# Row loads moved to the adjacency queue, adjacency tiles loaded in quarters, and gathered rows scaled by ScalarE during the stream

## The edit

Each adj tile is loaded by four DMAs of a quarter of the columns. `load_rows` moves from GpSimd's queue to SyncE's, which carries adj, behind tiles 15, 22, 40 and 56. While the stream runs (steps below 64) ScalarE scales the gathered rows, slot by slot, with a Copy whose scale is the exponent; behind the stream VectorE does it as before. VectorE makes the scores of a step before it closes the tiles of the step before; `l_sum` gets four columns, and ScalarE waits for a close four tiles back instead of two. Records are loaded one step ahead instead of two, ScalarE's table set is loaded at its start, and the tables `STEP` (at which step a tile is scored) and `BEHIND` (behind which gather a row is scattered) have new values.

```diff
--- before.py
+++ after.py
@@ -57,6 +57,9 @@
 HUB_KEEP = 400
 GSTEP = 32
 BUFS = 4
+CHUNKS = 4
+
+LOADS = [15, 22, 40, 56]
 RECORDS = 8
 RESULTS = 8
 
@@ -103,12 +106,12 @@
 
 
 
-STEP = [18, 19, 20, 20, 21, 21, 22, 22, 23, 23, 24, 24, 25, 25, 26, 26, 39, 43, 45, 47, 48, 50, 52, 53, 54, 56,
-    57, 58, 59, 60, 61, 64, 65, 66, 67, 68, 69, 70, 71, 72, 73, 74, 75, 75, 76, 76, 77, 78, 79, 80, 81, 82,
-    83, 84, 85, 86, 87, 87, 88, 88, 89, 89, 90]
-BEHIND = [5, 6, 8, 8, 10, 10, 12, 12, 16, 16, 16, 16, 16, 16, 16, 16, 20, 21, 23, 24, 25, 26, 27, 28, 29, 30, 31,
-    32, 33, 34, 35, 36, 37, 38, 39, 40, 41, 42, 43, 44, 45, 46, 48, 48, 50, 50, 51, 52, 53, 54, 55, 56, 57,
-    58, 59, 60, 62, 62, 62, 62, 62, 62, 62]
+STEP = [19, 19, 20, 20, 21, 21, 22, 22, 23, 23, 24, 24, 25, 25, 26, 26, 39, 43, 45, 46, 47, 48, 49, 50, 51, 52,
+    52, 53, 54, 54, 55, 61, 62, 62, 63, 63, 64, 64, 65, 65, 66, 66, 67, 67, 68, 68, 69, 70, 71, 72, 73, 74,
+    75, 76, 77, 78, 78, 79, 79, 80, 80, 81, 81]
+BEHIND = [6, 6, 8, 9, 11, 11, 13, 13, 16, 16, 16, 16, 16, 16, 16, 16, 20, 21, 23, 24, 25, 26, 27, 28, 29, 31, 31,
+    32, 34, 34, 35, 36, 38, 38, 40, 40, 42, 42, 44, 44, 46, 46, 48, 48, 50, 50, 51, 52, 53, 54, 55, 56, 57,
+    58, 59, 61, 61, 62, 62, 62, 62, 62, 62]
 LAST = STEP[-1] + 2
 AT_STEP = {n: [q for q in range(NR) if STEP[q] == n] for n in range(-3, LAST + 1)}
 SCATTER_BEHIND = {n: [q for q in range(NR) if BEHIND[q] == n] for n in range(NR)}
@@ -288,7 +291,7 @@
         prob = [sb(f"prob{i}", [P, 49]) for i in range(2)]
         m_max = sb("m_max", [P, 1])
         m_neg = [sb(f"m_neg{i}", [P, 1]) for i in range(2)]
-        l_sum = [sb(f"l_sum{i}", [P, 1]) for i in range(2)]
+        l_sum = sb("l_sum", [P, BATCH])
         l_inv = sb("l_inv", [P, 1])
         t_stats = sb("t_stats", [P, 6])
         t_mv = sb("t_mv", [P, BATCH, 2])
@@ -378,20 +381,41 @@
 
         @block.sync
         def _(sp):
-            sp.dma_start(a_buf[:, 0, :], adj[STREAM[0] * P:(STREAM[0] + 1) * P, :]).then_inc(s_a[0], 16)
+            def load_tile(n):
+                for c in range(CHUNKS):
+                    cols = slice(c * (N // CHUNKS), (c + 1) * (N // CHUNKS))
+                    sp.dma_start(a_buf[:, n % 2, cols], adj[STREAM[n] * P:(STREAM[n] + 1) * P, cols]).then_inc(
+                        s_a[n % 2], 16)
+
+            def load_rows(g):
+                a, n, _ = GROUPS[g]
+                if g == 0:
+                    sp.wait_ge(s_constants, 1)
+                    for i in range(2):
+                        sp.wait_ge(s_tab[i], 16 * (BATCHES // 2))
+                elif g >= 2:
+                    sp.wait_ge(s_rec, 16 * sum(m for _, m, _ in GROUPS[:g - 1]))
+                sp.dma_start(rec[g][:, :, 0:D], x[a * P:(a + n) * P, :].rearrange(
+                    "(t p) c -> p t c", p=P)).then_inc(s_recin, 16)
+                sp.dma_start(rec[g][:, :, D:LISTS], h_table[a * P + 1:(a + n) * P + 1, :].rearrange(
+                    "(t p) c -> p t c", p=P)).then_inc(s_recin, 16)
+
+            load_tile(0)
             sp.dma_start(w0_sb[:], W0).then_inc(s_w, 16)
             sp.dma_start(w0_rhs[:, D:D + 1], a_r).then_inc(s_w, 16)
             sp.dma_start(w0_rhs[:, D + 1:D + 2], a_s).then_inc(s_w, 16)
             sp.dma_start(b0_col[:], b0.rearrange("(p a) -> p a", a=1)).then_inc(s_w, 16)
             sp.dma_start(w1_sb[:], W1).then_inc(s_w, 16)
             sp.dma_start(xs[:, :, :], x.rearrange("(t p) c -> p t c", p=P)).then_inc(s_xin, 16)
-            sp.dma_start(a_buf[:, 1, :], adj[STREAM[1] * P:(STREAM[1] + 1) * P, :]).then_inc(s_a[1], 16)
+            load_tile(1)
             sp.dma_start(b1_col[:], b1.rearrange("(p a) -> p a", a=1)).then_inc(s_b1, 16)
             sp.dma_start(b1_rep[:], b1.rearrange("(a d) -> a d", a=1).to_broadcast([P, D])).then_inc(s_b1, 16)
             sp.dma_start(hub_x[:], x[0:P, :]).then_inc(s_hin[0], 16)
             for n in range(2, T):
                 sp.wait_ge(s_packed, n - 1)
-                sp.dma_start(a_buf[:, n % 2, :], adj[STREAM[n] * P:(STREAM[n] + 1) * P, :]).then_inc(s_a[n % 2], 16)
+                load_tile(n)
+                if n in LOADS:
+                    load_rows(LOADS.index(n))
                 if n == 24:
                     sp.wait_ge(s_rTsb, 1)
                     sp.dma_start(r_row.rearrange("a (t p) -> (a t) p", p=P), r_colT[:]).then_inc(s_rrow, 16)
@@ -532,21 +556,10 @@
             pool.affine_select(out=upper, in_=upper, compare_op=ALU.is_gt, fill=0.0, base=0,
                                pattern=[[1, P]], channel_multiplier=-1).then_inc(s_c1, 1)
 
-            def load_rows(g):
-                a, n, _ = GROUPS[g]
-                pool.dma_start(rec[g][:, :, 0:D], x[a * P:(a + n) * P, :].rearrange(
-                    "(t p) c -> p t c", p=P)).then_inc(s_recin, 16)
-                pool.dma_start(rec[g][:, :, D:LISTS], h_table[a * P + 1:(a + n) * P + 1, :].rearrange(
-                    "(t p) c -> p t c", p=P)).then_inc(s_recin, 16)
-
             for b in range(BATCHES):
                 pool.wait_ge(s_row, b + 1)
                 pool.dma_start(h_table[b * BATCH * P + 1:(b + 1) * BATCH * P + 1, :].rearrange(
                     "(u p) c -> p u c", p=P), stage[b % 2][:]).then_inc(s_tab[b % 2], 16)
-            for i in range(2):
-                pool.wait_ge(s_tab[i], 16 * (BATCHES // 2))
-            pool.wait_ge(s_constants, 1)
-            load_rows(0)
             pool.wait_ge(s_neutral, 1)
             pool.dma_start(h_table[0:1, :], neutral[0:1, :]).then_inc(s_tabn, 16)
             pool.wait_ge(s_tabn, 16)
@@ -558,8 +571,6 @@
                 for i in range(n):
                     pool.indirect_dma_start(records[g], bass.IndirectOffsetOnAxis(rank[:, g, i:i + 1], 0),
                                             rec[g][:, i, :], None).then_inc(s_rec, 16)
-                if g < 3:
-                    load_rows(g + 1)
                 pool.wait_ge(s_rec, 16 * sum(m for _, m, _ in GROUPS[:g + 1]))
                 pool.dma_start(srec[g][:], records[g][:, LISTS:].rearrange("(t p) c -> p t c", p=P)).then_inc(
                     s_srec, 16)
@@ -727,10 +738,20 @@
             def exponents(q):
                 k = A_SLOTS[q] + 1
                 act.wait_ge(s_e, q + 1)
-                if q >= 2:
-                    act.wait_ge(s_att, q - 1)
+                if q >= BATCH:
+                    act.wait_ge(s_att, q - BATCH + 1)
                 act.activation(prob[q % 2][:, 0:k], e_sc[q % 2][:, 0:k], ACT.Exp, bias=m_neg[q % 2][:, 0:1],
-                               accum_out=l_sum[q % 2][:, 0:1]).then_inc(s_p, 1)
+                               accum_out=l_sum[:, q % BATCH:q % BATCH + 1]).then_inc(s_p, 1)
+
+            def scale_rows(q):
+                k = A_SLOTS[q]
+                act.wait_ge(s_p, q + 1)
+                for j in range(k):
+                    row = ring[:, A_AT[q] + j, 0:D]
+                    act.activation(row, row, ACT.Copy, scale=prob[q % 2][:, j:j + 1])
+                act.wait_ge(s_tin[q % RECORDS], 32 * (q // RECORDS) + 16)
+                own_row = trec[:, q % RECORDS, D:2 * D]
+                act.activation(own_row, own_row, ACT.Copy, scale=prob[q % 2][:, k:k + 1]).then_inc(s_scaled, 1)
 
             def tile_normalize(q):
                 c = q % BATCH
@@ -789,6 +810,7 @@
                 act.wait_ge(s_hstep[l], t * 8 + 7)
                 act.activation(hub_y[:], psV[0][:, D:2 * D], ACT.Copy, scale=hub_rstd[:, 0:1]).then_inc(s_hstep[l], 1)
 
+            act.preload_act_table_set("natural_log_exp_and_others")
             copy_words(0)
             for n in range(LAST + 1):
                 if n + 1 in DENSE_STEP:
@@ -814,10 +836,12 @@
                 if n == 13:
                     act.wait_ge(s_rT, 1)
                     act.activation(r_colT[:], psH[0][0:T, 0:P], ACT.Copy).then_inc(s_rTsb, 1)
-                for q in AT_STEP[n + 2] if n + 2 <= LAST else []:
+                for q in AT_STEP[n + 1] if n < LAST else []:
                     load_record(q)
                 for q in AT_STEP[n]:
                     exponents(q)
+                    if n < T:
+                        scale_rows(q)
                 if n == HUB_SUMS - 1:
                     dense_exponents(0, 0)
                 if HUB_SUMS <= n < HUB_NORM:
@@ -867,7 +891,7 @@
             def pack(n):
                 if n >= 2:
                     pe.wait_ge(s_drained, n - 1)
-                pe.wait_ge(s_a[n % 2], 16 * (n // 2 + 1))
+                pe.wait_ge(s_a[n % 2], 16 * CHUNKS * (n // 2 + 1))
                 for h in range(2):
                     rows = a_half[:, n % 2, h * 4 * WORDS:(h + 1) * 4 * WORDS, 1].rearrange(
                         "p (g k n) -> p g k n", k=PLANES, n=P)
@@ -1290,7 +1314,7 @@
                 c = q % BATCH
                 row = trec[:, q % RECORDS, 0:D]
                 dve.wait_ge(s_summed, q + 1)
-                dve.reciprocal(l_inv[:], l_sum[q % 2][:])
+                dve.reciprocal(l_inv[:], l_sum[:, c:c + 1])
```

(8 more changed lines are left out.)

## What the kernel has to compute

```python
h = jnp.maximum(_layernorm(x, axis=-1), 0.0)
H = h @ W.T + b                                   # layer 0
s, r = H @ a_s, H @ a_r
e = leaky_relu(A * s + A * r.T, negative_slope=0.2)
att = softmax(where(A > 0, e, -9e15), axis=1)
x = x + att @ H
h = jnp.maximum(_layernorm(x, axis=-1), 0.0)
p = jnp.maximum(adj @ (h @ weight) + bias, 0.0)   # layer 1
x = x + max over neighbours j of p[j]
```

## Where the time went without the edit

| | before |
|---|---|
| time, median of 3 runs | 2808.29 us (2807.74 to 2811.02) |
| the profiled execution: time, span | 2811.33 us, 2809.3 us |
| VectorE busy | 1561.1 us (56%) |
| GpSimd busy | 1611.5 us (57%) |
| TensorE busy | 1012.2 us (36%) |
| ScalarE busy | 441.6 us (16%) |
| chain that ended last | GpSimd 37%, issue 18%, VectorE 15%, TensorE 14%, DMA 8% |

### Its profile

How to read it: one execution, slowest core, us unless ns; L and a number is a source line. 1 busy time by engine, 2 the same in 40 slices (tenths; PEclk the granted TensorE clock), 3 DMA queues, 4 the chain that set the end, 5 groups by cost and what they waited for, 6 DMA issues and landing times.

```text
span 2809.3 us, 20029 instructions
## 1 busy us (share of the span) xinstructions
PE 1012.2 (36%) x4702; PEld 592.6 (21%) x4772; DVE 1561.1 (56%) x4160; ACT 441.6 (16%) x880; POOL 1611.5 (57%) x1628
## 2 busy tenths in 40 slices
PE   3664244445044755244346999910000000000000
PEld 1441133311033433243343444400000000000000
DVE  6888788888066867552555555536656761002212
ACT  2741023410001123253470000000000000000000
POOL 0012665020557774775747567367767777667776
PEclk8887667777576877567658999955555555555555
DMA  9999776569567998234423222151241111222121
GB/s 359 363 367 411 214 248 240 201 283 406 154 202 263 414 375 325 58 79 107 138 63 80 59 78 75 38 129 51 65 60 54 51 52 51 49 48 54 51 51 46
DMA packets 121039, 450.34 MB, mean 160 GB/s; under 512 B 31666, under 2 KB 69636, under 8 KB 112596
## 3 DMA queue, kind: packets, MB, share of 16 engines
q1 hardware_dynamic: 42676, 304.96, 27.6%
q0 software_dynamic: 55488, 123.23, 18.5%
q10 hardware_dynamic: 22752, 20.82, 2.4%
HBM read 409.76 MB, written 39.12 MB: 160 GB/s over the span
## 4 chain that ended last, share of the span: by engine, by line
POOL 37%; issue 18%; DVE 15%; PE 14%; DMA 8%; DVEq 5%; ACT 1%; ACTq 0%; SPq 0%; POOLq 0%
POOL ring L647 22%; PE psV L1046 12%; POOL ring L575 10%; DMA srec<-records 2%; DMA ring<-h_table,srec 2%; POOL records L559 2%; POOL out L653 2%; DVE words L1172 2%; DVEq L1171 2%; DVE ring L1277 1%; PE psH L931 1%; DMA a_buf<-in_adj 1%; DVE words L1163 1%; DVE words L1167 1%; DVEq L1166 1%
## 5 line engine op out<-in xcount | busy, mean ns | idle before, releaser
L575 POOL DMA_INDIRECT ring<-h_table,srec x523 | 539.5, 1031 | 266.8 <-issue 155.0
L647 POOL DMA_INDIRECT ring<-p_table,srec x554 | 545.8, 985 | 188.1 <-issue 167.5
L1284 DVE TENSOR_TENSOR ring<-ring 128x128 f32<-128x128 f32 (+6 forms) x302 | 147.5, 488 | 569.8 <-DMA ring<-p_table,srec 415.0
L931 PE MATMUL psH<-ring,ident 128*128 128x128 f32 x1046 | 198.6, 368 | 439.9 <-DVEq L1279 439.9
L875 PE MATMUL psV<-a_buf,bit_ident 128*128 128x512 bf16 x1024 | 298.2, 453 | 114.7 <-DMA a_buf<-in_adj 82.4
L931 PEld LDWEIGHTS psH<-ring,ident 128*128 128x128 f32 x1046 | 187.4, 277 | 455.6 <-issue 455.4
L1046 PE MATMUL psV<-rec_all,a_buf 128*128 128x512 bf16 x987 | 221.7, 379 | 1.2
L1056 PE MATMUL psH<-ones_row,flag_col 128*1 128x1 f32 x2 | 0.2, 163 | 594.3 <-DVEq L1513 594.3
L610 POOL DMA_INDIRECT ring<-y_table,srec x177 | 173.3, 979 | 56.0 <-issue 55.7
L875 PEld LDWEIGHTS psV<-a_buf,bit_ident 128*128 128x128 bf16 x1024 | 110.3, 110 | 285.7 <-issue 138.7
L559 POOL DMA_INDIRECT records<-rec_all,rank x63 | 61.9, 983 | 169.1 <-DVEq L1249 150.5
(11 more groups left out here) (234 smaller groups left out, 2220.1 us busy)
## 6 DMA issues: line engine op xcount, KB each, us to landing
a_buf<-in_adj SPq DMA_DIRECT2D x64, 4096.0 KB, 16.5
ring<-p_table,srec POOLq DMA_INDIRECT x554
ring<-h_table,srec POOLq DMA_INDIRECT x523
packed<-wbuf ACTq DMA_DIRECT2D x32, 256.0 KB, 13.9
a_buf<-packed SPq DMA_DIRECT2D x8, 1024.0 KB, 6.8
trec<-records ACTq DMA_DIRECT2D x63, 128.5 KB, 2.3
h_table<-stage POOLq DMA_DIRECT2D x16, 258.0 KB, 9.4
a_buf<-r_row SPq DMA_DIRECT2D x1, 4096.0 KB, 17.2
```

Of the source, the lines that this page charges most:

```text
L575: pool.indirect_dma_start(ring[:, A_AT[q] + j, :], None, h_table, bass.IndirectOffsetOnAxis(srec_u[g][:, i, LIST + j:LIST + j + 1], 0)).th ...
L647: pool.indirect_dma_start(ring[:, C_AT[n] + j, 0:D], None, p_table, bass.IndirectOffsetOnAxis(slot, 0)).then_inc(s_rows[n % BUFS], 16)
L931: pe.matmul(psH[q % 2][:, 0:D], ident[:], ring[:, A_AT[q] + j, 0:D], start=(j == 0), stop=False)
L1284: dve.tensor_tensor(ring[:, at:at + h, 0:D], ring[:, at:at + h, 0:D], ring[:, at + n - h:at + n, 0:D], op)
```

## A guess before measuring

GpSimd's gathers from group 1 on were taken to set the last attention row, with everything behind it shifting. 110 - 30 - 25 + 20 = 75 us of gain gave 2,733 us, between 2,670 and 2,800.

## Timing with the edit

Run time went down by 5.5%.

The changed kernel takes 2655.27 us (2650.14 to 2658.84, 8 runs) against 2808.01 us (2806.83 to 2813.35, 8 runs): a ratio of 0.9452, 95% interval 0.9442 to 0.9462, 152.7 us less. The profiled execution took 2655.31 us, with a span of 2653.6 us.

A forecast was written before the change was run, and what follows sets the result against it.

The forecast's parts named there:

- deductions of 55 us: Before the last attention row: 30 us off for group 1's first tile, 25 us off for row loads ahead of adj tiles.
- 20 us were added: 27 tiles behind the stream or near its end: scores ahead of close hide the exponents' wait, about 1 us a tile.
- The bound: First 1,480 us: from group 1 on GpSimd sets the last attention row, about 1.25 us a gather; what follows only shifts.
- 110 us earlier: Group 1's first gather, at 717.66 us before: moves forward by about 110 us through shorter waits and an earlier ranking.
- 40 us from an earlier ranking: VectorE ahead of group 1's ranking: about 40 us of the scaling and exponent waits it gives up fall there.
- 70 us from the shorter waits for records and lists: Group 1's two waits on GpSimd: with row loads on adj's queue they shrink from 88 us to about 18.
- 30 us were taken off: Group 1's first tile: its 47 slots are scaled, at ScalarE's 0.4 us each, and summed before the ring takes more.
- 25 us were taken off: Adj's queue: row loads standing ahead of adj tiles cost 25 us of the gain.
- The way to the other side: Stream stalls of 100 us and ring holds of 60 us outweigh 130 us of gain; slower by over 0.2%, chance 0.12.

## Afterwards

### Why the prediction was wrong in its size, and right in its direction

Forecast were 2,733 us, 75 us less, between 2,670 and 2,800 us. Measured were 2655.27 us, 152.7 us less, outside the range. **The main cause of the gain is the cut of the adj tiles into quarters by columns, which makes the pieces that share the DMA engines 8 KB instead of 32 KB: put alone into the kernel before, it took it from 2807.5 to 2733.0 us, about half of the gain.** The prediction gave it no term. The other half: 58 us more with everything else changed but the row loads' place (2674.6 us), and 19 us more with the row loads moved too.

Put into the prediction's own sum, the span became 155.7 us shorter instead of 75. Of the 80.7 us between, 9.2 lie in group 1's first gather, 37.4 in deductions of 55 us of which 17.6 came about, and 34.1 in the later stretches, where 20 us were added and 54.1 came.

- *The bound was right.* It said that from group 1 on GpSimd sets the last attention row and that everything behind it shifts. The last attention row came 154.4 us earlier, the end of the span 155.7.
- *Group 1's first gather was to come 110 us earlier; it came 119.2.* Both terms were near in number: 40 us from an earlier ranking, measured 44.4; 70 us from the shorter waits for records and lists, measured 74.8. The ranking was put down to the scaling that VectorE gives up. With VectorE scaling again it came 26.0 us later, with whole tiles 8.6 us later, and what makes the rest was not run by itself.
- *The 70 us were right as a number by luck, and wrong as a cause.* They were put down to the row loads on GpSimd's queue. Group 1's wait for the records does not come from them: with the row loads on adj's queue but tiles whole it was 40.64 us; with the row loads on GpSimd's queue and tiles by quarters it was 4.14 us. Only the wait for the lists depends on them, and on the tiles too: 48.47 us with both as before, 19.73 with quarters, 14.57 with the row loads moved, 9.88 with both. Undone alone, the row loads' move costs 19 us of the changed kernel's gain, the quarters 49, both 119. The trace of the kernel before could have told: the records were issued ahead of the row loads and yet took 39.45 us. The Trainium skill, page "DMA: Bandwidth & Descriptors", section "Queues, rings and completion order", says that each DMA engine takes the queues it has work for in turn and changes only between packets. By that rule a small descriptor waits longer when a packet of adj is larger, and the traces agree in direction, 40.64 us beside 32 KB pieces and 5.83 beside 8 KB; that the wait fell to a seventh and not to a quarter the rule alone does not give. With four DMAs and still 32 KB pieces the wait was 29.99 us and the time 2690.43 us, so the size of the pieces gives 35 of the quarters' 49 us.
- *30 us were taken off because the ring had to wait for the first tile of 47 slots; this was too much.* From the first gather to the gather behind that tile 106.9 us went by, 89.3 before: 17.6 us, for this deduction and the next together. ScalarE was taken at 0.4 us a slot, 19 us for the tile. One instruction took 0.388 us, but they overlap, and the 47 took 13.83 us; VectorE's scaling had taken 6.43. From scoring to the last scaled row 7.4 us were lost. Another 7.4 us were lost ahead of the scoring, from the first gather until the 47 slots had landed; why they landed later was not settled. The sum itself was 2.7 us shorter, and the remaining 5.5 us belong to the next point.
- *25 us were taken off, with no row behind them, for row loads ahead of adj tiles; this step failed.* SyncE's queue did take 30.75 us to issue group 2's, and TensorE did wait longer for adj, 127.1 us against 46.5. But that wait comes with the quarters and not with the row loads: it was 55.9 us with whole tiles and the row loads on adj's queue, and 145.3 us with quarters, alone or with the row loads put back on GpSimd's queue. And little of it reached the path. TensorE began the sum of the 47 slots 5.7 us behind the last scaled row, 0.2 before, because it first packed an adj tile that had landed late; without that the sum would still have had to wait for ScalarE until 688.51 us. From 705 us on GpSimd gathered without a longer gap until group 2, in 233.2 us against 249.9.
- *20 us were added because scores made ahead of closes would hide the exponents' wait; this was too little, and its own working, 27 tiles at about 1 us, gives 28.* Behind group 1's first tile about 54 us were gained: group 1's further gathers 16.7, group 2's waits 20.6 (the prediction had counted only group 1's) and group 2's gathers 22.9, before some 6 were given back behind group 3's first scatter. Of the 22.9 us, 18.3 stay with VectorE scaling again, and quarters alone give 2.5: most of it goes with the order of scores and close, the step tables or the smaller edits. Of the 16.7 us, 15.6 come from ScalarE's scaling: with VectorE scaling in the stream a gather took 1023 ns to issue instead of 978. The prediction counted what VectorE would save and not that its scaling slows GpSimd. A gather beside a scaling of 2.96 us took 3.63 us, others 0.94; all 19 gathers over 1.3 us from 280 to 1100 us stood beside a scaling. The Trainium skill, page "SBUF — State Buffer", section "SBUF: two separate sides", says that a VectorE operation with two inputs in SBUF and a GpSimd operation that reads SBUF lock a shared port, so that the later one stands still; the trace agrees in that pair, where the scaling began 0.15 us ahead.
- *The scaling as a whole* is worth 45 us: with VectorE scaling again the changed kernel took 2700.31 us, 26.0 of it by group 1's later ranking.
- *What stays open.* From the kernel before with quarters (2733.0 us) to the changed kernel with row loads on GpSimd's queue (2674.6) lie 58 us, made by the scaling, the order of scores and close, the step tables and the smaller edits; with the loads left as before the same edits gain 30.7 us. Only the scaling was run by itself. The way to the other side, at about 2,838 us, did not come about: of the stream's delay some 5.5 us reached the path, and the ring waited longer only for the first tile.

The steps that failed are thus the cause of the 70 us, which was given to the instruction that was moved while the larger part lay in a line that moves no work at all; the 55 us of deductions, of which 17.6 came about; and the later stretches, for which the shorter waits of group 2 and the slowing of the gathers by VectorE's scaling got no term.

### What to carry to other kernels

When a small scatter or list load takes tens of microseconds beside a large stream, look first at the pieces in which the stream is cut: here pieces of 8 KB in place of 32 KB brought the wait from 40.64 to 5.83 us. The stream's reader paid for it, TensorE's wait rose from 55.9 to 127.1 us, but only some 5.5 us of that reached the end. Two remedies for one wait are not added up; the row loads' move and the quarters were worth 19 and 49 us with the other in place and 70 and 100 without. Before an engine's work is moved, see in the trace what its instructions do to the instructions of other engines beside them, not only how long they take.

### What the runs showed of the hardware

- DMAs that each fill a block of 32 consecutive partitions ran the stream at 220 to 248 GB/s in the first four of the page's 40 slices, against 355 to 405 for quarters by columns, and the kernel took 3204.75 us. With every fourth partition, again 32 partitions of whole rows each, the stream ran at 350 to 405 GB/s there and the kernel took 2690.43 us: it is the block, not the count of partitions, that costs.
- VectorE's scaling lengthens the issue of a gather by GpSimd that falls beside it, 3.63 us against 0.94 in the longest scaling of group 0, though the two share no data at that moment.
- Smaller pieces of the stream move waiting from the small transfers to the stream: with quarters alone in the kernel before, group 1's wait for its records fell from 39.45 to 4.10 us and TensorE's total wait for adj rose from 46.5 to 145.3 us. The kernel became 74.5 us faster all the same, since the first wait was on the chain that set the end and nearly all of the second was not.
